# Three steps of a projection moved behind the first multiplication, and a copy that reads strided instead of writing strided, in a graph layer's start

**Profile.** How to read it: one execution, slowest core, us unless ns; L and a number is a source line. 1 busy time by engine, 2 the same in 40 slices (tenths; PEclk the granted TensorE clock), 3 DMA queues, 4 the chain that set the end, 5 groups by cost and what they waited for, 6 DMA issues and landing times.

```text
span 1027.8 us, 9124 instructions
## 1 busy us (share of the span) xinstructions
PE 1005.0 (98%) x3311; PEld 444.0 (43%) x3311; DVE 931.2 (91%) x459; ACT 931.6 (91%) x484; POOL 803.5 (78%) x1075
## 2 busy tenths in 40 slices
PE   8899899999999999999999999999999999999995
PEld 5644344444444444444444444444444444444432
DVE  0879999999999989999998999999899999989992
ACT  7797998989899998989989898998989899899993
POOL 6477988889888878878887897888798788878301
PEclk9899999999999999999999999999999999999998
DMA  9968998989798888979888897988889798888601
GB/s 317 347 217 295 319 312 273 302 270 329 249 312 293 284 283 283 320 246 313 292 285 285 273 322 248 317 291 282 290 271 319 250 321 281 282 296 288 208 1 32
DMA packets 167711, 282.57 MB, mean 275 GB/s; under 512 B 83056, under 2 KB 100080, under 8 KB 167664
## 3 DMA queue, kind: packets, MB, share of 16 engines
q0 software_dynamic: 147456, 269.03, 78.5%
q1 hardware_dynamic: 19632, 12.73, 4.1%
q10 hardware_dynamic: 576, 0.20, 0.1%
HBM read 277.17 MB, written 4.19 MB: 274 GB/s over the span
## 4 chain that ended last, share of the span: by engine, by line
PE 90%; DVE 5%; issue 2%; DMA 1%; ACT 1%; SPq 0%; POOL 0%; POOLq 0%; ACTq 0%
PE acc L546 80%; PE work L535 6%; DVE t_tiles L332 2%; DVE a_tiles L323 2%; PE acc L523 2%; PE work L513 1%; DMA g_sb<-in_x 1%; PE acc L554 1%; PE work L504 1%; ACT t_tiles L414 0%; DVE a_tiles L325 0%; DVE stats L302 0%; SPq L251 0%; ACT g_sb L443 0%; DVE y_sb L297 0%
## 5 line engine op out<-in xcount | busy, mean ns | idle before, releaser
L546 PE MATMUL acc<-t_tiles,g_sb 128*128 128x512 f32 x2048 | 897.1, 596 | 2.3 <-ACT t_tiles L414 1.5
L638 POOL DMA_DIRECT2D a_tiles<-in_adj x1024 | 745.1, 736 | 164.9 <-PE work L535 105.0
L546 PEld LDWEIGHTS acc<-t_tiles,g_sb 128*128 128x128 f32 x2048 | 384.2, 190 | 491.4 <-issue 485.0
L332 DVE STREAM_TRANSPOSE t_tiles<-a_tiles 128x4096 f32<-128x4096 f32 x128 | 568.1, 4438 | 29.2 <-ACT a_tiles L392 28.1
L414 ACT ACTIVATE t_tiles<-t_tiles 128x4096 f32<-128x4096 f32 x127 | 458.6, 3611 | 61.4 <-DVE t_tiles L332 60.9
L392 ACT ACTIVATE a_tiles<-a_tiles 128x4096 f32<-128x4096 f32 x104 | 375.4, 3610 | 2.9 <-DVE a_tiles L325 2.9
L325 DVE TENSOR_SCALAR a_tiles<-a_tiles 128x4096 f32<-128x4096 f32 x104 | 234.8, 2258 | 6.4 <-DMA a_tiles<-in_adj 6.4
L323 DVE SCALAR_TENSOR_TENSOR a_tiles<-a_tiles 128x4096 f32<-128x4096 f32 x24 | 105.3, 4386 | 28.0 <-DMA a_tiles<-in_adj 28.0
L535 PE MATMUL work<-a_tiles,fold_bf 128*32 128x512 bf16 x960 | 65.9, 393 | 3.1 <-issue 3.1
L616 POOL TENSOR_TENSOR o_sb<-y_sb,mean 128x512 f32<-128x512 f32 x15 | 26.5, 1765 | 39.1 <-DVE var_eps L317 38.8
L535 PEld LDWEIGHTS work<-a_tiles,fold_bf 128*32 128x32 bf16 x960 | 19.9, 94 | 54.9 <-issue 40.6
(11 more groups left out here) (49 smaller groups left out, 125.4 us busy)
## 6 DMA issues: line engine op xcount, KB each, us to landing
a_tiles<-in_adj POOLq DMA_DIRECT2D x1024, 256.0 KB, 4.8
x_sb<-in_x SPq DMA_DIRECT2D x16, 256.0 KB, 2.7
out_dram<-o_sb SPq DMA_DIRECT2D x16, 256.0 KB, 3.3
g_sb<-in_x SPq DMA_DIRECT2D x3, 1024.0 KB, 10.5
g_sb<-in_x SPq DMA_DIRECT2D x4, 256.0 KB, 3.9
eye_sb<-in_eye ACTq DMA_DIRECT2D x1, 64.0 KB, 3.3
wp_sb<-in_L_gnn_W_proj ACTq DMA_DIRECT2D x1, 64.0 KB, 3.7
wg_sb<-in_L_gnn_W_gcn ACTq DMA_DIRECT2D x1, 64.0 KB, 6.2
```

Of the source, the lines that this page charges most:

```text
L332: V.transpose(t_tiles[:, k % T_RING, :].rearrange("p (b i r) -> p i b r", i=STRIPS, r=32), a_chunk(k).rearrange("p i (b r) -> p i b r", r= ...
L546: ins = T.matmul(acc[:, g % 2, :], g_sb[:, c, b, :], t_tiles[:, k % T_RING, b * GROUP:(b + 1) * GROUP], start=(c == 0 and b == 0), stop=(c ...
L638: pool.dma_start(a_tiles[32 * q + j:32 * q + 32:4, n % A_RING, :, :], strips[j::4, :, at:at + RUN]).then_inc(a_loaded[n % A_RING], 16)
```

**Old kernel.**

- median of three runs: 1029.28 us (1027.27 to 1030.33)
- profiled execution, its own time: 1029.57 us
- span of its trace: 1027.8 us
- TensorE (PE) busy: 1005.0 us, 98%
- VectorE (DVE) busy: 931.2 us, 91%
- ScalarE (ACT) busy: 931.6 us, 91%
- GpSimd (POOL) busy: 803.5 us, 78%
- adj queue, share of 16 DMA engines: 78.5%
- chain that ended last: PE 90%, DVE 5%, issue 2%, DMA 1%, ACT 1%

**Task.**

```python
sim  = tanh(adj * adj)
filt = sim * (adj > 0)
new_adj = the 350 largest entries of each row of filt, the others 0
h2   = tanh(x @ W_proj + b_proj)
feat = relu(new_adj @ (h2 @ W_gcn) + b_gcn)
out  = layernorm(x + feat)
```

**Patch.** Thirteen steps of G stay ahead of multiplication 0. The steps 13, 14 and 15 come behind multiplication 0 and fold 0. Steps 12 to 15 write four banks that nothing else uses at the time, so they wait for fewer copies; multiplications wait for the copies of the G that they read. On ScalarE the filter of chunk 0 becomes one instruction behind copy 10, and the filter of chunk 1 comes ahead of the copies 13 to 15. The copy of turned x reads with a stride and writes contiguously. The projection waits for its own weight and bias, no longer for W_gcn.

```diff
--- before.py
+++ after.py
@@ -28,7 +28,8 @@
 ON_VECTOR = 8
 PRE_BEHIND, G_BEHIND = 2, 7
 HEAD = 3
-FIRST_TANH = 15
+FIRST_TANH = 17
+G_EARLY = 13
 LEAD = 2
 WARM = 10
 STEP_BITS = 30
@@ -97,11 +98,17 @@
 
         acc = ctx.enter_context(nc.psum_tensor("acc", [D, 2, GROUP], F32))
         work = ctx.enter_context(nc.psum_tensor("work", [D, 6, GROUP], F32))
+        late_banks = (work[:, 4, :], acc[:, 1, :], work[:, 5, :], work[:, 3, :])
+
+        def g_bank(m):
+
+            return acc[:, m % 2, :] if m < X_STEPS - 4 else late_banks[m - X_STEPS + 4]
 
 
         warm_set = sem("warm_set")
         eye_loaded = sem("eye_loaded")
-        weights_loaded = sem("weights_loaded")
+        proj_loaded = sem("proj_loaded")
+        gcn_loaded = sem("gcn_loaded")
         consts_loaded = sem("consts_loaded")
         x_first_loaded = [sem(f"x_first_loaded{q}") for q in range(4)]
         x_wide_loaded = [sem(f"x_wide_loaded{w}") for w in range(1, WIDES)]
@@ -382,9 +389,9 @@
         def _(act):
             S = nc.scalar
             act.dma_start(eye_sb[:, :], eye).then_inc(eye_loaded, 16)
-            for dst, src in ((wp_sb[:, :], w_proj), (bp_sb[:, :], b_proj.rearrange("(d a) -> d a", a=1)),
-                             (wg_sb[:, :], w_gcn)):
-                act.dma_start(dst, src).then_inc(weights_loaded, 16)
+            act.dma_start(wp_sb[:, :], w_proj).then_inc(proj_loaded, 16)
+            act.dma_start(bp_sb[:, :], b_proj.rearrange("(d a) -> d a", a=1)).then_inc(proj_loaded, 16)
+            act.dma_start(wg_sb[:, :], w_gcn).then_inc(gcn_loaded, 16)
             act.sem_inc(f_counted, 4)
 
             def square(k):
@@ -420,36 +427,34 @@
 
 
             g_flat = g_sb[:, :, :, :].rearrange("p c b d -> p (c b d)")
-            for s in range(X_STEPS + G_BEHIND):
+            def copy_g(m):
+                act.wait_ge(g_ready, m + 1)
+                S.activation(g_flat[:, m * GROUP:(m + 1) * GROUP], g_bank(m), ACT.Copy).then_inc(g_copied, 1)
+
+            for s in range(G_EARLY + G_BEHIND):
                 if s < X_STEPS:
                     act.wait_ge(xt_ready, s + 1)
                     if s >= 4:
                         act.wait_ge(pre_ready, s - 3)
-                    S.activation(x_t[s % 4][:, :].rearrange("d (p t) -> d t p", t=TILES),
-                                 work[:, s % 3, :].rearrange("d (t p) -> d t p", t=TILES), ACT.Copy).then_inc(xt_copied, 1)
+                    S.activation(x_t[s % 4][:, :].rearrange("d (p t) -> d p t", t=TILES),
+                                 work[:, s % 3, :].rearrange("d (t p) -> d p t", t=TILES), ACT.Copy).then_inc(xt_copied, 1)
                 m = s - PRE_BEHIND
                 if 0 <= m < X_STEPS:
                     w, q = divmod(m, 4)
                     if m == 0:
-                        act.wait_ge(weights_loaded, 48)
+                        act.wait_ge(proj_loaded, 32)
                     act.wait_ge(pre_ready, m + 1)
                     if w >= 2:
                         act.wait_ge(g_ready, 4 * (w - 1))
                     S.activation(h2_t[:, w % 2, :, q, :], work[:, 3 + m % 3, :].rearrange("p (m r) -> p m r", r=32),
                                  ACT.Tanh, bias=bp_sb[:, :]).then_inc(h2_ready, 1)
-                m = s - G_BEHIND
-                if m >= 0:
-                    act.wait_ge(g_ready, m + 1)
-                    S.activation(g_flat[:, m * GROUP:(m + 1) * GROUP], acc[:, m % 2, :], ACT.Copy).then_inc(g_copied, 1)
-                part = s - FIRST_TANH
-                if 0 <= part < TILES:
-                    act.wait_ge(turned, 1)
-                    t = t_tiles[:, 0, part * CHUNK:(part + 1) * CHUNK]
-                    ins = S.activation(t, t, ACT.Tanh)
-                    if part == TILES - 1:
-                        ins.then_inc(filtered, 1)
-            for k in range(1, HEAD - 1):
-                filter(k)
+                if s >= G_BEHIND:
+                    copy_g(s - G_BEHIND)
+                if s == FIRST_TANH:
+                    filter(0)
+            filter(1)
+            for m in range(G_EARLY, X_STEPS):
+                copy_g(m)
             act.wait_ge(consts_loaded, 64)
 
             for k in range(ALL):
@@ -491,7 +496,21 @@
             for n in range(WARM):
                 T.matmul(work[:, 5, :], junk[:, 0, 0, 0:D], junk[:, 0, 0:2, :].rearrange("p s n -> p (s n)"), start=True, stop=True)
             pe.wait_ge(eye_loaded, 16)
-            for s in range(X_STEPS + G_BEHIND):
+            def make_g(m):
+                w, n = divmod(m, 4)
+                pe.wait_ge(h2_ready, 4 * w + 4)
+                if m == 0:
+                    pe.wait_ge(gcn_loaded, 16)
+                if 2 <= m < X_STEPS - 4:
+                    pe.wait_ge(g_copied, m - 1)
+                elif m == X_STEPS - 3:
+                    pe.wait_ge(g_copied, m - 1)
+                for b in range(TILES):
+                    rows = h2_t[:, w % 2, n * TILES + b, :, :].rearrange("p q r -> p (q r)")
+                    ins = T.matmul(g_bank(m)[:, b * D:(b + 1) * D], rows, wg_sb[:, :], start=True, stop=True)
+                ins.then_inc(g_ready, 1)
+
+            for s in range(G_EARLY + G_BEHIND):
                 if s < X_STEPS:
                     w, q = divmod(s, 4)
                     if w == 0:
@@ -506,23 +525,14 @@
                 m = s - PRE_BEHIND
                 if 0 <= m < X_STEPS:
                     if m == 0:
-                        pe.wait_ge(weights_loaded, 48)
+                        pe.wait_ge(proj_loaded, 32)
                     pe.wait_ge(xt_copied, m + 1)
                     if m >= 3:
                         pe.wait_ge(h2_ready, m - 2)
                     T.matmul(work[:, 3 + m % 3, :], wp_sb[:, :], x_t[m % 4][:, :], start=True, stop=True)\
                         .then_inc(pre_ready, 1)
-                m = s - G_BEHIND
-                if m >= 0:
-                    w, n = divmod(m, 4)
-                    pe.wait_ge(h2_ready, 4 * w + 4)
-                    if m >= 2:
-                        pe.wait_ge(g_copied, m - 1)
-                    for b in range(TILES):
-                        rows = h2_t[:, w % 2, n * TILES + b, :, :].rearrange("p q r -> p (q r)")
-                        ins = T.matmul(acc[:, m % 2, b * D:(b + 1) * D], rows, wg_sb[:, :], start=True, stop=True)
-                    ins.then_inc(g_ready, 1)
-            pe.wait_ge(g_copied, X_STEPS)
+                if s >= G_BEHIND:
+                    make_g(s - G_BEHIND)
 
             def fold_slot(n):
 
@@ -542,6 +552,10 @@
                 if c == 0 and g >= 1:
                     pe.wait_ge(y_ready, g + 1)
                 pe.wait_ge(filtered, k + 1)
+                if k == 0:
+                    pe.wait_ge(g_copied, X_STEPS - 5)
+                elif k < CHUNKS:
+                    pe.wait_ge(g_copied, max(X_STEPS - 5, 2 * c + 2))
                 for b in range(BLOCKS):
                     ins = T.matmul(acc[:, g % 2, :], g_sb[:, c, b, :], t_tiles[:, k % T_RING, b * GROUP:(b + 1) * GROUP],
                                    start=(c == 0 and b == 0), stop=(c == CHUNKS - 1 and b == BLOCKS - 1))
@@ -554,12 +568,14 @@
                     ins = T.transpose(acc[:, g % 2, t * D:(t + 1) * D], feat[:, t * D:(t + 1) * D], eye_sb[:, :])
                 ins.then_inc(feat_turned, 1)
 
+            multiply(0)
+            pe.wait_ge(fold_ready, 1)
+            fold_slot(0)
+            for m in range(G_EARLY, X_STEPS):
+                make_g(m)
             for k in range(ALL):
                 g, c = divmod(k, CHUNKS)
-                if k == 1:
-                    multiply(0)
-                    pe.wait_ge(fold_ready, 1)
-                if k % 2 == 1 and k < LAST:
+                if k % 2 == 1 and 1 < k < LAST:
                     fold_slot(k // 2)
                 if 2 <= k < CHUNKS:
                     multiply(k - 1)
```

**Estimate beforehand.** The prediction took TensorE to bound nearly the whole kernel; an earlier start and fourth load, less low clock and late steps, would shift everything by 4 to 7.5 us, likeliest 5.7, to 1023.6 us, range 1021.0 to 1027.0.

**Effect.** Change in run time: -0.51%.

| | before | after |
|---|---|---|
| median | 1028.72 us (1027.27 to 1030.33) | 1023.34 us (1022.77 to 1024.58) |
| ratio | | 0.9949, 95% interval 0.9937 to 0.9961 |
| profiled execution, its span | 1029.57, 1027.8 us | 1022.84, 1021.1 us |
| TensorE busy | 1005.0 us | 1001.5 us |
| ScalarE busy | 931.6 us | 926.1 us |

The kernel got 0.5% faster: 4.0 to 6.5 us by the interval.

What follows compares the result with a forecast made beforehand.

Steps and rivals of the forecast that it cites:

- a low clock in multiplication 0: At the start of multiplication 0: TensorE idles some 2.4 us ahead, so part of it runs at low clock, costing 2 to 3 us.
- the slow fold: Fold 4, behind TensorE's 3.12 us hole, takes 1.65 us; with the hole gone or smaller it speeds up, no size given.
- Multiplication 0 starts near 42.4 us: Ahead of multiplication 0: chunk 0's filter runs from about 38.8 to 42.4 us, so multiplication 0 starts 7.3 us earlier.
- What counts is how early TensorE gets into its stream: From multiplication 0 to the last group TensorE's chain runs unbroken but for one hole, so its earlier entry is what counts.
- The earlier load takes 4 to 6 us out of VectorE's wait, fold 4 near 101 us: Fourth load: earlier fold 0 frees its buffer, cutting 4 to 6 us from VectorE's 6.05 us wait; fold 4 starts near 101.
- No gain from the copy and the split weights: The other copy and earlier projection lie in a stretch bounded by TensorE or the load of x: no gain.
- The three late steps: Steps of G behind fold 0: they take 2.6 to 3 us back, so multiplication 1 gains only 1 to 4 us.

**Why the prediction was right.**

The kernel took 1023.34 us instead of 1028.72, where 1023.6 was forecast. The main cause: fold 0 runs 7.5 us earlier (49.31 against 56.78 us), so the fourth load of adj, which waits for that fold, is issued at 50.71 us instead of 58.17. VectorE then no longer waits 6.05 us for chunk 6, and TensorE reaches fold 4 5.1 us earlier (100.90 against 106.01 us); another 1.6 us are the clock, which fell right behind fold 4 before and stayed up after. The proof from both sides: with the change in place, but the fourth load held back to 58.54 us, the kernel took 1030.2 us, nothing gained (ratio 1.0005, 0.9994 to 1.0016); in the kernel before with nothing but fold 0 moved ahead of step 13 of G, it took 1024.87 us, the ratio of the whole change (0.9949, 0.9932 to 0.9966).

That the forecast came within 0.3 us is in part luck. The gain is 5.4 us by the medians and 6.7 us between the two traces, against 5.7 forecast, and in the sum stood a low clock in multiplication 0 that this trace doesn't show, while the slow fold had no size.

Point by point:

- **Multiplication 0 starts near 42.4 us.** It started at 42.24. ScalarE's filter of chunk 0, as one instruction right behind copy 10, ended the wait in which the tanhs and copies of G stood behind a chunk that wasn't yet turned. The clock of 0.77 that the prediction gave to the last four steps of G is the mean of 35 to 50 us; the steps themselves ran mostly at 0.50 (42 to 48 us).
- **What counts is how early TensorE gets into its stream.** This sentence, with which the prediction opened, was wrong as the main cause. With the load held back, TensorE started multiplication 1 3.0 us earlier than before, and gave it all back: 1.73 us of idle ahead of multiplication 5 and 3.52 us ahead of fold 4. With the fold moved alone it started multiplication 0 1.2 us later, and the gain was there. What the head start adds once the load is early is small and not settled: with the fold moved alone fold 4 came at 102.89 us, in the change at 100.90, and in the change with the old copies, where the clock fell in multiplication 0, at 102.41; the times of the three (1024.87, 1023.34 and 1024.22 us) overlap in their runs. The chain of waits put the stretch down to TensorE, since TensorE was busy nearly throughout; its one hole of 3.12 us before, named only "issue", was where VectorE's wait 30 us earlier came out.
- **The earlier load takes 4 to 6 us out of VectorE's wait, fold 4 near 101 us.** All 6.05 us went, and fold 4 came at 100.90 us. This second step of the prediction is the one that holds the sum. It needs fold 0 to end early, for which 4 to 7 us were forecast; it was 7.5 us.
- **Part of multiplication 0 at the low clock, at 2 to 3 us; multiplication 1 gains 1 to 4 us.** In the trace of the change the clock stayed at 1.00 and multiplication 1 gained 4.7 us (53.11 against 57.79). In two of the variants, with a like idle of 2.40 and 2.83 us ahead of multiplication 0, the clock did fall and multiplication 0 took 8.83 us instead of 7.13: a cost of 1.7 us. The six executions of the change fall into two groups: 1022.77 to 1022.93 us at mean clocks of 0.996 and 0.997, and 1023.75 to 1024.58 us at 0.994 and 0.995. The trace is one of the first group. So the term was there in two variants, and may have been there in half of the executions of the change (no trace shows where their clock fell); where it was seen it was smaller than forecast.
- **The slow fold behind the hole speeds up.** Fold 4 took 1.09 instead of 1.65 us, and the multiplication behind it was quicker too: 1.6 us in all, the difference of the time from fold 4 to the last fold (799.73 and 798.11 us). The prediction named it without a size.
- **No gain from the copy and the split weights.** Each copy took 0.60 us instead of 1.10, and ScalarE's busy time fell by 5.5 us, yet with both undone the ratio to before was 0.9945 (0.9929 to 0.9962) against 0.9949 for the change. TensorE was busy without a break from 12 to 35 us before and after, so the copies were off its path there, and with the old copies ScalarE still waited 0.31 us for the turned chunk ahead of the filter.
- **The three late steps.** With all of G ahead again, and the filter early, the kernel took 1024.93 us (0.9954, 0.9937 to 0.9971), against 1023.34 for the change. Their own share is some 1.6 us by the medians, if there is one; the intervals overlap, and it stays open.

The trace of the change also shows what holds the start now. VectorE works without a wait from its first chunk at 29.45 us to 79.84 us, ScalarE follows it, and TensorE waits for the two of them three times on the way to fold 4 (0.65, 0.49 and 1.31 us). No run tested a faster VectorE or an earlier first chunk.

**What to carry to other kernels.**

Where a ring of buffers is reloaded on a release, find which instruction gives the first release: a short one (1.1 us here) that stands behind 14 us of other work in an in-order engine can hold up the whole pipeline, and moving it alone may give most of what a reordering gives (here 4.7 of the 6.7 us between the traces). A hole in a busy engine is to be followed back through the engines that feed it, here from TensorE at 106 us to VectorE's wait at 77 us and to a load issued at 58 us. A head start of the bounding engine is worth only as much as its next input is early as well: here 3.0 us of it were worth nothing while the load came late.

**What the runs showed of the hardware that was not expected.**

**The clock after nearly the same idle.** The change and the variant of it with the fourth load held back run the same instructions on TensorE ahead of multiplication 0, and idle 2.41 and 2.40 us there. Windows of 2 us (length, busy PE, granted clock, DMA share, GB/s); the change:

```profile
40.00:42.00 2.00, 0.00 (x0) 1.00 1.04 343
42.00:44.00 2.00, 1.75 (x4) 1.00 1.08 338
44.00:46.00 2.00, 2.00 (x6) 1.00 1.06 343
```

The variant:

```profile
40.00:42.00 2.00, 0.00 (x0) 1.00 1.05 342
42.00:44.00 2.00, 1.81 (x4) 0.89 1.07 333
44.00:46.00 2.00, 2.00 (x3) 0.50 1.07 347
```

One stayed at 2.4 GHz, the other fell to 1.2 GHz, and multiplication 0 took 7.13 and 8.83 us. The Trainium skill, "TensorE: Matmul & The Clock Gate", section "What's actually happening", says that the point at which the clock rises after a start varies between runs of one kernel. It says so of the rise; these two traces show something like it for the fall. The kernel before spread from 1026.38 to 1031.8 us over its executions, at mean clocks of 0.995 down to 0.989, so differences of 1 to 2 us between single traces of this kernel may be the clock's.

**A strided read cost ScalarE nothing, a strided write nearly doubled the copy.** The copy of turned x from PSUM took 1.10 us when it wrote float32 to SBUF in steps of 16 bytes, and 0.60 us when it read PSUM in steps of 512 bytes and wrote contiguously; the copy of G, contiguous on both sides, takes 0.60 us. Before (copy of turned x):

```profile
11.63 1.10 ACT L428 ACTIVATE feat<-work 128x512 f32<-128x512 f32 x1
```

After (copy of turned x, copy of G):

```profile
26.33 0.59 ACT L439 ACTIVATE feat<-work 128x512 f32<-128x512 f32 x1
...
28.02 0.60 ACT L432 ACTIVATE g_sb<-acc 128x512 f32<-128x512 f32 x1 [0.20 <-PE acc L510]
```

The Trainium skill, "SBUF — State Buffer", section "Door 1: The DMA port swizzle", says that an SBUF access that goes on to a new line of 16 bytes pays for it; the strided write, one element to each such line, agrees (1.10 against 0.60 us).
